# Accumulating the MLP's second product over its four quarters in PSUM, and storing the second half's output batch by batch

## The edit

The units `("o", b)` leave the rotation of `pj`. The second product of batch b accumulates over the 16 heads of all four quarters in its own bank, `q_banks[b]` (the two `scores` and the two `tp` banks), and VectorE adds each bank into `xa` once, behind the last quarter. TensorE frees `w2`'s buffer itself in the first three quarters. In the first half VectorE splits the context before the tokens and key weights, and the four adds come last. The second half's attention waits for the adds before it writes `scores`. The first half's output still goes by one store; the second half's by four, each behind its batch's add.

```diff
-MU = [places(names + [("o", b) for b in range(HB)]) for names in MLP_HEADS]
+MU = [places(names) for names in MLP_HEADS]
...
-            sp.wait_ge(out_done, 16 * (HALVES + 1))
+            sp.wait_ge(out_done, 16 * (HALVES + HB))
...
-                    pool.wait_ge(pj_ready, PJ_AT[0]["end"])
+                    pool.wait_ge(mlp_summed, HB)
                     empty_rows()
...
                 pe.wait_ge(pj_free, at["l0"] + PJ)
+                if hf == 1:
+                    pe.wait_ge(sums_added, HB)
...
+                    use_o = hf * WO_H + 1 + NG + m
                     for b in range(HB):
-                        def ready2(h):
+                        for h in range(HPG):
                             if b == 0:
+                                pe.wait_ge(w_ready["o"], use_o * DC + h + 1)
                                 pe.wait_ge(pj_free, mpj + mu["q", h] + 1 + PJ)
-                        out_part(mpj, hf * WO_H + 1 + NG + m, mu["o", b], b, (qo_hi, qo_lo), ready2)
+                            last = three(q_banks[b][0:L, :], [q[:, h, b * L:(b + 1) * L] for q in (qo_hi, qo_lo)],
+                                         (w_hi["o"][:, h, :], w_lo["o"][:, h, :]), m == 0 and h == 0,
+                                         m == MLPG - 1 and h == HPG - 1)
+                        if m == MLPG - 1:
+                            last.then_inc(mlp_summed, 1)
+                        elif b == HB - 1:
+                            last.then_inc(w_free["o"], 1)
...
-                act.wait_ge(pj_free, at["end"] + PJ)
-                act.dma_start(out[hf * T:(hf + 1) * T, :].rearrange("(b p) n -> p b n", p=L),
-                              xa[0:L, :, :]).then_inc(out_done, 16)
+                if hf == 0:
+                    act.wait_ge(sums_added, HB)
+                    act.dma_start(out[0:T, :].rearrange("(b p) n -> p b n", p=L), xa[0:L, :, :]).then_inc(out_done, 16)
+                else:
+                    for b in range(HB):
+                        act.wait_ge(sums_added, HB + b + 1)
+                        act.dma_start(out[T + b * L:T + (b + 1) * L, :], xa[0:L, b, :]).then_inc(out_done, 16)
...
-                    if hf == 0 and m == MLPG - 1:
-                        split_x(1)
-                        wk0_rest(1)
-                    for b in range(HB):
-                        out_part(mpj, mu["o", b], b, stat=False)
-                        if b == 0 and hf == 0:
-                            split_ctx(1, m, mpj + mu["n", SC - 1] + 1)
+                    if hf == 0:
+                        split_ctx(1, m, mpj + mu["n", SC - 1] + 1)
+                        if m == MLPG - 1:
+                            split_x(1)
+                            wk0_rest(1)
+                for b in range(HB):
+                    dve.wait_ge(mlp_summed, hf * HB + b + 1)
+                    if b == HB - 1:
+                        dve.sem_inc(w_free["o"], 1)
+                    nc.vector.tensor_tensor(xa[0:L, b, :], q_banks[b][0:L, :], xa[0:L, b, :], ALU.add).then_inc(sums_added, 1)
```

More of the change, by code:

```diff
@@ L393, in xattn_program @@
         post_inv = sem("post_inv")
+        mlp_summed, sums_added = sem("mlp_summed"), sem("sums_added")
         mask_in, bo_in, rows_ready, out_done = sem("mask_in"), sem("bo_in"), sem("rows_ready"), sem("out_done")
```

## What the kernel has to compute

```python
def _forward(x, xf_1, xf_2, ...):
    h = _layer_norm(x, ln1_scale, ln1_offset)
    x = x + _cross_attention(h, xf_1, ...)
    h = _layer_norm(x, ln2_scale, ln2_offset)
    x = x + _cross_attention(h, xf_2, ...)
    h = _layer_norm(x, ln_mlp_scale, ln_mlp_offset)
    h = jax.nn.gelu(h @ w_fc1 + b_fc1, approximate=False) @ w_fc2 + b_fc2
    return x + h
```

## Where the time went without the edit

| | |
|---|---|
| median of 3 runs | 2457.11 us (2449.81 to 2460.05) |
| profiled execution, its own time | 2455.36 us |
| its span | 2453.3 us |
| PE busy | 2311.3 us, 94% |
| DVE busy | 1401.8 us, 57% |
| ACT busy | 998.9 us, 41% |
| POOL busy | 766.4 us, 31% |
| mean granted clock of TensorE | 0.985 |
| share of PE in the chain that ended last | 34% |

### Profiler output for the unedited kernel

How to read it: one execution, slowest core, us unless ns; L and a number is a source line. 1 busy time by engine, 2 the same in 40 slices (tenths; PEclk the granted TensorE clock), 3 DMA queues, 4 the chain that set the end, 5 groups by cost and what they waited for, 6 DMA issues and landing times. The chain is left out here.

```text
span 2453.3 us, 36589 instructions
## 1 busy us (share of the span) xinstructions
PE 2311.3 (94%) x13464; PEld 2078.5 (85%) x13464; DVE 1401.8 (57%) x3146; ACT 998.9 (41%) x2195; POOL 766.4 (31%) x823
## 2 busy tenths in 40 slices
PE   6798899999999999998989979999999999999988
PEld 6576899998989999997877769899998999998976
DVE  4697645454565455456549955454546645455564
ACT  3695434243433333243239944343333424243420
POOL 3142332415141423313641341514142331405055
PEclk9899999999999999999999999999999999999999
DMA  8531323233323323234363213333232323233222
GB/s 275 166 98 33 96 86 104 87 94 114 99 86 96 96 82 110 81 99 142 129 202 98 73 49 92 116 95 97 85 96 90 106 81 100 91 101 103 83 72 80
DMA packets 134533, 250.46 MB, mean 102 GB/s; under 512 B 31151, under 2 KB 54831, under 8 KB 133335
## 3 DMA queue, kind: packets, MB, share of 16 engines
q10 hardware_dynamic: 44552, 126.75, 16.9%
q1 hardware_dynamic: 89807, 121.38, 16.3%
HBM read 223.19 MB, written 29.48 MB: 103 GB/s over the span
## 5 line engine op out<-in xcount | busy, mean ns | idle before, releaser
L671 POOL TENSOR_SCALAR wk_hi<-raw 128x512 fp32r<-128x512 f32 (+1 forms) x84 | 53.2, 634 | 902.5 <-DMA raw<-in_wk 745.3
L1412 ACT ACTIVATE probs<-scores,prm 112x376 f32<-112x376 f32 x256 | 147.0, 575 | 342.9 <-DVE prm L1805 342.9
L791 PE MATMUL pj_two<-ctx_hi,wk_hi 128*128 128x376 f32 x708 | 243.7, 344 | 6.3 <-DVE rr L1566 4.0
L1566 DVE TENSOR_TENSOR rr<-pj_two,rr 128x448 fp32r<-128x448 f32 (+2 forms) x223 | 146.9, 660 | 172.0 <-ACT rr L1174 171.8
L792 PE MATMUL pj_two<-ctx_lo,wk_hi 128*128 128x376 f32 x708 | 239.0, 338 | 0.0
L793 PE MATMUL pj_two<-ctx_hi,wk_lo 128*128 128x376 f32 x708 | 238.2, 337 | 0.0
L791 PE MATMUL pj_two<-pt_hi,nat 125*128 125x448 f32 x531 | 198.8, 374 | 9.3 <-issue 9.0
L673 POOL TENSOR_TENSOR wb_lo<-raw,wb_hi 128x512 fp32r<-128x512 f32 x152 | 199.9, 1315 | 12.7
L1568 DVE SCALAR_TENSOR_TENSOR k_lo<-pj_two,cur,k_hi 128x375 fp32r<-128x375 f32 x167 | 101.3, 607 | 173.0 <-ACT k_hi L1176 172.4
L793 PE MATMUL pj_two<-pt_hi,nat 125*128 125x448 f32 x531 | 195.4, 368 | 0.0
L792 PE MATMUL pj_two<-pt_lo,nat 125*128 125x448 f32 x531 | 195.3, 368 | 0.0
(11 more groups left out here) (278 smaller groups left out, 6581.9 us busy)
## 6 DMA issues: line engine op xcount, KB each, us to landing
nat<-nat_scratch ACTq DMA_DIRECT2D x256, 384.0 KB, 3.7
raw<-in_wq SPq DMA_DIRECT2D x72, 256.0 KB, 3.2
raw<-in_wo SPq DMA_DIRECT2D x72, 256.0 KB, 2.6
raw<-in_wk SPq DMA_DIRECT2D x64, 256.0 KB, 3.8
raw<-in_wv SPq DMA_DIRECT2D x64, 256.0 KB, 4.2
raw<-in_w SPq DMA_DIRECT2D x64, 256.0 KB, 2.9
nat_scratch<-rr ACTq DMA_DIRECT2D x7, 1536.0 KB, 6.3
k_hi<-keys_scratch SPq DMA_DIRECT2D x32, 188.0 KB, 2.6
```

The costliest lines, as they stand in the source:

```text
L671: nc.gpsimd.tensor_scalar(hi, src, 1.0, 0.0, ALU.mult, ALU.add).then_inc(split_hi, 1)
L791: nc.tensor.matmul(dst, l_hi, r_hi, start=first, stop=False)
L1412: nc.scalar.activation(probs[0:L, h, 0:SK], scores[n % SCR][0:L, 0:SK], ACT.Exp, bias=neg_max[0:L, h:h + 1], accum_out=row_sum[0:L, h:h + ...
L1566: i = nc.vector.tensor_tensor(dst, src, hi.bitcast(F32), ALU.subtract)
```

## On the chip

About level: a run takes 0.20% less time than it did.

| | before | after |
|---|---|---|
| median of 20 runs each | 2455.49 us (2449.81 to 2460.88) | 2450.90 us (2443.34 to 2456.43) |
| ratio | | 0.9980, 95% interval 0.9972 to 0.9988 |
| profiled execution, its own time | 2455.36 us | 2450.62 us |
| its span | 2453.3 us | 2448.7 us |
| last add's end to the span's end | 5.27 us | 2.73 us |

The account below looks back on a forecast made before the run. The prediction took TensorE to bound the kernel, in the MLP as well. It summed 2457.1 - 2.3 (seam) - 1.8 (end) = 2453.0 us, range 2445 to 2460, with 0.90 on a result within 0.5%.

Parts of the forecast that it names:

- Step 1: Both halves' MLPs: twelve of sixteen adds, 0.69 us each, leave VectorE but off the path that sets the end; worth nothing.
- Step 2: Between the halves: batch 3's product no longer waits for VectorE's late add, and TensorE carries the shift on; 2.3 us saved.
- Step 3: Kernel's end: only 224 KB instead of 896 KB is stored behind the last add; 1.5 to 2 us saved.
- the moving of bytes: Last store: about 2 us of the 5.2 us behind its issue, beyond the fixed part; three quarters of it goes away.
- The way to the other side: Clock fall moves from the seam into a dense second-half stretch; about 2462 us. Slower by over 0.5% had chance 0.05.

## Review

### Why the prediction came true in its total, and not in one of its steps

The prediction was 2453.0 us in a range of 2445 to 2460, 0.17% faster; measured were 2450.9 us and 0.20% faster. The range is wider than the gain and holds the time of the kernel before as well (2455.5 us), so it tests little. The total of 4.1 us came near the measured one partly by luck: the 2.3 us that it gave to the seam were found in no trace, and in their place stand some 2.4 us that no stretch of the traces accounts for.

**The main cause** of the measured gain, as far as it can be shown, is the end of the kernel: the second half's output leaves in four stores of 224 KB, each behind its batch's add, in place of one of 896 KB behind the last. From the last add to the end of the span are 2.73 us, before 5.27 us, 2.5 us less. Four more kernels with the four stores have 2.75 to 2.78 us there, among them the old kernel with nothing but the four stores (2.75 us); two more with one store at the end have 5.31 us. That is about half of the 4.9 us. The ratios go with it, though none is sharp enough to show it alone: put into the old kernel the four stores took 0.0006 off (1.5 us; 0.9994, 0.9983 to 1.0005), and put onto the accumulation 0.0013 (3.2 us; from 0.9993 to 0.9980).

**Step 1, the adds: no time lost or won that a trace shows.** The prediction gave no time to the twelve adds a half that leave VectorE. Between the last three quarters of the second half's MLP TensorE kept its distance to the kernel before (the start of the same matmul in both traces, at times of the kernel before) to 0.05 us in the changed kernel and to 0.0 us with all sixteen adds put back in the same banks. With those adds back the kernel's ratio was 0.9987 (0.9975 to 0.9999), against 0.9980, so a small worth of the adds elsewhere is not excluded; no trace shows one. The step held as far as the traces go.

**Step 2, the seam: in the traces this step failed.** It read a wait of TensorE of 2.33 us for an add stuck behind VectorE's key weights, said that four banks of their own remove it, and that "Behind it the stage is paced by TensorE and carries the shift on". The wait went, but the shift was not carried. With the wait alone taken out of the old kernel, TensorE was 4.2 us further ahead 12 us later, and then stood still 4.6 us for query weights: 2456.21 us against 2455.84 us, ratio 0.9998 (0.9988 to 1.0008), which by itself would still allow the 2.3 us. In the changed kernel the same wait is 2.85 us, and the 4.2 us that it had gained by 1252 us were lost again, with 0.4 us more, by 1262 us. Those weights come through a chain of two load buffers, the key pieces on VectorE and GpSimd's splits, and that chain ran no earlier: GpSimd began the split of the weights that TensorE waited for at 1257.63 us, the same split in the kernel before at 1255.08 us. When the weights were in time (with the first half's store issued later), TensorE waited 4.2 us in the first layer's value transposes instead, behind ScalarE, which was held for 6.28 us by the transfer of earlier keys to memory, and stood again within 0.2 us of where it had started the seam. In none of seven traces, six of them without the wait for the add, was TensorE more than 0.4 us further ahead at the start of the second half's first layer than it had been ahead of the seam. From 1240 to 1290 us the six without the wait lost 1.1 us on average against the kernel before, and the one that still had it lost 2.4 us. So the start of that layer is set, as these traces read, by what is loaded and stored around TensorE and not by TensorE. The one trace of the kernel before did not show the wait for the query weights, but not because TensorE came late: with the same code up to its last 10 us, and the same 2.3 us of waiting for the add, another kernel's trace has 3.0 us of it. What was wrong was to read "no wait here" in one trace as "TensorE has room here".

**Step 3, the end: right, a little small.** 1.5 to 2 us were expected, 2.5 us measured. The term mis-sized was the moving of bytes, which the prediction had put at 2 us without a row of the trace behind it: a store of 896 KB landed in 4.8 us, one of 224 KB in 2.3 us, so 672 KB took 2.5 us, about 275 GB/s, and at that rate, an estimate, all 896 KB would be 3.3 us of moving. The Trainium skill, "DMA: Bandwidth & Descriptors", section "Anatomy of one DMA", gives 2.0 us and bytes at 436 GB/s for a transfer issued by GpSimd. An estimate by it is 2.5 us and 4.1 us for the two sizes, and a gain of 1.6 us. The stores here are issued by ScalarE: the small one comes near it (2.3 us), the large one took 0.7 us longer (4.8 us), and the measurement decides.

**The rest.** 4.9 us less 2.5 us leave some 2.4 us (0.4 to 4.4) that no stretch of the traces holds. The accumulation without the four stores measured 0.9993 (0.9980 to 1.0006), which allows them and allows nothing. That they belong to the accumulation is likely all the same: with the four stores in all of them, four kernels with the accumulating kernel's four banks had ratios of 0.9980 to 0.9987, and the old banks 0.9994. By what mechanism is not shown. The profiled executions tempt one to find them at the start of the second half's MLP, where the changed kernel gained 2.6 us on the one before. That is not the change: every one of the seven later traces gained 1.8 to 3.1 us there, the two with the old banks as well, while the one profiled execution of the kernel before waited 4.8 us there and then had its clock at 0.60 for 4 us. And with the wait that the turning banks had made before a quarter's first product put back into the changed kernel, it still gained 2.9 us there, though its clock fell to 0.67 behind that wait; it took 2452.17 us, ratio 0.9983 (0.9973 to 0.9992), no worse than the other kernels with these banks. Whether the gain lies in how often, and how long, the waits behind the seam occur stays open; one trace of each kernel can't say.

**The way to the other side**, a fall of the clock moved into a dense stretch for some hundred microseconds, did not come: the mean granted clock was 0.985 before and 0.983 after. Short falls did move, behind the new wait at the seam too.

### What to carry to other kernels

A wait on the critical engine that you remove is worth only what the next chain beside it allows: follow the loads and buffers that this engine will meet earlier, even where one trace shows no wait, because the next execution of the same code may have it. Cut the last store into pieces behind the pieces of the last computation: here each piece but the last had landed (2.3 us) before the next was issued (2.8 us later), and only the last one's bytes stood at the end. For gains of a few microseconds in a span of 2450, don't divide the difference of two traces into causes; set several traces with the same code in that stretch side by side first.

### What the runs showed of the hardware

The same code met the same wait or not from one execution to the next: at the seam of the two halves the old code had no wait for the query weights in one trace and 3.0 us in another, with 2.3 us of waiting for the add in both. After a wait of 2.85 us the granted clock was 0.66 on average over the five microseconds that follow, that is at 1.2 GHz for most of them, in place of 2.4 GHz; these windows are of the changed kernel (PE, PEld, DVE, ACT, POOL busy with their instructions, granted clock, DMA share, GB/s):

```profile
1255.00:1260.00 5.00, 2.15 (x12) 1.86 (x12) 1.29 (x2) 1.06 (x2) 2.74 (x4) 1.00 0.47 137
1260.00:1265.00 5.00, 5.00 (x20) 4.67 (x19) 0.68 (x1) 0.63 (x1) 4.04 (x5) 0.66 0.52 165
```

Against the kernel before TensorE lost 4.6 us from 1252 to 1262 us, 2.85 us by waiting; the other 1.7 us go with the clock (five microseconds at 0.66 are 1.7 us short of full speed), so that this short wait cost more than half as much again.

A short wait doesn't always bring that fall. Behind the 2.3 us of waiting for the add, the same code had 0.78 in one trace and 1.00 in another. The kernel before, then the kernel with the stores by batches alone, whose product came 2.6 us later:

```profile
1250.00:1255.00 5.00, 5.00 (x22) 4.27 (x22) 1.51 (x7) 0.38 (x1) 2.86 (x5) 0.78 0.40 121
```

```profile
1250.00:1255.00 5.00, 4.50 (x22) 3.83 (x23) 4.15 (x9) 0.00 (x0) 4.30 (x4) 1.00 0.18 54
```
